# Gate and up matmul pairs on two alternating sets of PSUM banks, with new places for their readers on ScalarE and VectorE

**Trace summary.** How to read it: one execution, slowest core, us unless ns; L and a number is a source line. 1 busy time by engine, 2 the same in 40 slices (tenths; PEclk the granted TensorE clock), 3 DMA queues, 4 the chain that set the end, 5 groups by cost and what they waited for, 6 DMA issues and landing times.

```text
span 737.9 us, 8822 instructions
## 1 busy us (share of the span) xinstructions
PE 524.1 (71%) x2113; PEld 303.1 (41%) x2113; DVE 572.7 (78%) x1402; ACT 427.7 (58%) x1394; POOL 425.6 (58%) x284
## 2 busy tenths in 40 slices
PE   2504356877888887878787878888787687788542
PEld 1101224453545454535353545445453545364231
DVE  4129997998798989797989898988998899942333
ACT  4524044656676768476767675757673555455452
POOL 0073865768577676749585858584868485431100
PEclk9856587999899999899999999989998989889785
DMA  4553133515152435225251616160606020202001
GB/s 107 110 111 50 47 73 82 105 49 107 47 102 66 94 76 101 69 65 103 54 115 45 125 39 129 35 134 13 141 18 137 1 57 1 57 1 58 14 1 29
DMA packets 205716, 51.06 MB, mean 69 GB/s; under 512 B 163169, under 2 KB 205409, under 8 KB 205665
## 3 DMA queue, kind: packets, MB, share of 16 engines
q1 hardware_dynamic: 205664, 50.50, 32.3%
HBM read 27.93 MB, written 22.54 MB: 68 GB/s over the span
## 4 chain that ended last, share of the span: by engine, by line
DVE 43%; PE 19%; ACT 16%; issue 9%; POOL 7%; SPq 3%; DMA 3%; DVEq 0%; ACTq 0%; POOLq 0%
DVE states L847 8%; DVE ws_prod L831 7%; DVE scan_bank L836 6%; DVE outer_bank L838 6%; ACT zz L488 4%; PE ps_p L339 4%; PE ps_g L353 4%; ACT rr L488 4%; PE ps_h L367 3%; PE ps_z L398 2%; DVE xq L870 2%; POOL qs_prod L705 2%; DVE scan_bank L802 2%; POOL wu_rows L691 2%; DVE rs L807 2%
## 5 line engine op out<-in xcount | busy, mean ns | idle before, releaser
L705 POOL TENSOR_TENSOR qs_prod<-states,qn_rows 128x2048 f32<-128x2048 f32 x32 | 145.3, 4550 | 23.3 <-DVE states L847 23.3
L847 DVE TENSOR_TENSOR states<-states,outer_bank 128x128 f32<-128x128 f32 x512 | 145.0, 283 | 9.8
L339 PE MATMUL ps_p<-qs_prod,ident 128*128 128x256 f32 x512 | 123.1, 395 | 41.4 <-POOL qs_prod L705 28.0
L339 PEld LDWEIGHTS ps_p<-qs_prod,ident 128*128 128x128 f32 x512 | 98.3, 197 | 69.2 <-POOL qs_prod L705 28.6
L656 POOL TENSOR_TENSOR wu_rows<-raw,rs 128x512 f32<-128x512 f32 x16 | 23.3, 1454 | 158.0 <-DVE nmean_rs L799 122.3
L836 DVE TENSOR_REDUCE scan_bank<-ws_prod 128x64 f32<-128x576 f32 x128 | 97.1, 758 | 3.3
L831 DVE TENSOR_TENSOR ws_prod<-scan_bank,states 128x512 f32<-128x512 f32 x128 | 88.2, 689 | 4.5
L838 DVE TENSOR_TENSOR outer_bank<-scan_bank,kb_rows 128x512 f32<-128x512 f32 x128 | 89.1, 696 | 2.9
L348 PE MATMUL ps_g<-yT,wg 128*128 128x512 f32 x128 | 72.0, 646 | 23.6 <-ACT pool_gate L504 21.0
L353 PE MATMUL ps_g<-yT,wu 128*128 128x512 f32 x128 | 76.1, 680 | 16.4 <-DVE act L879 16.4
L697 POOL TENSOR_TENSOR act<-pool_gate,pool_up 128x512 f32<-128x512 f32 x32 | 41.0, 1282 | 47.4 <-ACT pool_up L505 26.7
(11 more groups left out here) (106 smaller groups left out, 1081.6 us busy)
## 6 DMA issues: line engine op xcount, KB each, us to landing
d_qkv<-qkvT SPq DMA_DIRECT2D x48, 256.0 KB, 4.7
raw<-d_qkv SPq DMA_DIRECT2D x32, 384.0 KB, 3.6
xa<-in_L_attn_hidden_states SPq DMA_DIRECT2D x64, 64.0 KB, 2.2
d_o<-o_lane SPq DMA_DIRECT2D x16, 256.0 KB, 2.2
xr<-in_L_attn_hidden_states SPq DMA_DIRECT2D x64, 64.0 KB, 2.1
oT<-d_o SPq DMA_DIRECT2D x16, 256.0 KB, 3.5
out<-yout SPq DMA_DIRECT2D x64, 64.0 KB, 3.1
d_stat<-ssT SPq DMA_DIRECT2D x32, 32.0 KB, 1.9
```

What stands on the lines that cost most here:

```text
L339: last = mm(ps_o, ident[:], qs_prod[half][:, k, :], start=(k == 0), stop=(k == DK - 1))
L705: tt(qs_prod[half][:].rearrange("p k (t s v) -> p t s v k", s=SL, v=DK), states[:, t0:t0 + HALF].rearrange("p t (s v k) -> p t s v k", s=S ...
L847: V.tensor_tensor(states[:, t0 + i, :], states[:, (t0 + i - 1) % T, :], outer[:, i, :], ALU.subtract).then_inc(scan_ok, 1)
```

**Starting point.**

| what | value |
|---|---|
| time, median of 3 runs | 737.56 us (732.42 to 738.24) |
| profiled execution: its own time | 739.58 us |
| profiled execution: span | 737.9 us |
| VectorE (DVE) busy | 572.7 us, 78% |
| TensorE (PE) busy | 524.1 us, 71% |
| ScalarE (ACT) busy | 427.7 us, 58% |
| GpSimd (POOL) busy | 425.6 us, 58% |
| mean granted TensorE clock | 0.889 |

**Task.**

```
x = rmsnorm(hidden, ln1); q, k = l2norm(silu(x @ Wq)), l2norm(silu(x @ Wk))
v = silu(x @ Wv); beta = sigmoid(x @ Wb)
for each token t:                        # the scan, state S is 8 x 8 for each head
    S = S + beta[t] * outer(k[t], v[t] - S^T k[t]);  o[t] = S^T q[t]
h = hidden + o @ Wo
y = rmsnorm(h, ln2)
h = h + (silu(y @ Wg) * (y @ Wu)) @ Wd   # Wg, Wu: 128 x 512, Wd: 512 x 128
w1 = layernorm(hidden + h)
out = layernorm(w1 + fp8(w1 / iscale) * iscale @ (W8 * wscale)^T + bias)
```

**Patch.** Pairs 0 and 2 keep `ps_g[0]` and `ps_g[1]`; pairs 1 and 3 use `ps_x` for the gate and `ps_p` for the up product. PE issues the four pairs one behind the other, ahead of the output projection of segment s-1 and of the transposes of the quantised data; before, pair 2 stood between these two and pair 3 behind the transposes. The other users of `ps_x` and `ps_p` get waits on the readers of the pairs. On ACT the copy of `ssT` goes first, gates 0 and 1 stand ahead of the store values `yout`, gates 2 and 3 right behind them, and the scaling `xn` moves from ahead of all gates to a place behind the squares of h. On DVE the products move from behind slots 43 and 45 to behind slots 33 and 36, and the slots of the quantisation and of the pair sums move by up to three places.

```diff
-QUANT_SLOTS = (26, 27, 30, 33, 38)
-GATED_SLOTS = (43, 45)
-PAIR_SLOT = 32
+QUANT_SLOTS = (26, 28, 31, 34, 37)
+GATED_SLOTS = (33, 36)
+PAIR_SLOT = 29
+        gate_up_banks = (ps_g, (ps_x, ps_p))
 # sum_read_out
+                if half == 0:
+                    wait(pe, act_ok, done(n - 1) * VC)
 # gate_up
                 if c == 0:
                     pe.wait_ge(yT_ok, n + 1)
                     wait(pe, act_ok, n * VC)
+                elif c == 1:
+                    wait(pe, ssT_ok, done(n + 5))
+                    wait(pe, o_ok, done(n + 2) * 2)
                 else:
-                    pe.wait_ge(silu_ok, n * FC + c)
-                mm(ps_g[0][:], wg[:, c * P:(c + 1) * P], yT[:], start=True, stop=True)
-                if 0 < c <= PC:
-                    pe.wait_ge(up_ok, n * PC + c)
-                elif c > PC:
-                    pe.wait_ge(act_ok, n * VC + c - PC)
-                mm(ps_g[1][:], wu[:, c * P:(c + 1) * P], yT[:], start=True, stop=True).then_inc(gu_ok, 1)
+                    pe.wait_ge(silu_ok, n * FC + c - 1)
+                    pe.wait_ge(up_ok, n * PC + c - 1)
+                to_gate, to_up = gate_up_banks[c % 2]
+                mm(to_gate[:], wg[:, c * P:(c + 1) * P], yT[:], start=True, stop=True)
+                mm(to_up[:], wu[:, c * P:(c + 1) * P], yT[:], start=True, stop=True).then_inc(gu_ok, 1)
 # project
+                elif i == 1:
+                    wait(pe, act_ok, done(n - 4) * VC)
 # order on PE
+                    wait(pe, silu_ok, done(s - 2) * FC)
                     transposes(ps_x, xn, ident, xtr_ok)
...
                 if has(-2):
-                    gate_up(s - 2, 0)
-                if has(-2):
-                    gate_up(s - 2, 1)
+                    for c in range(FC):
+                        gate_up(s - 2, c)
                 if has(-1):
                     ...
                     add(ps_h, xr[1 - par], True)
                 if has(-1):
                     attention_out(s - 1)
-                if has(-2):
-                    gate_up(s - 2, 2)
                 if has(-3):
+                    wait(pe, silu_ok, done(s - 1) * FC)
                     pe.wait_ge(quant_ok, (s - 3) * 5 + 5)
                     wait(pe, ssT_ok, done(s + 3))
                     wait(pe, xqT_ok, s - 3)
                     transposes(ps_q, xq, identh, xqtr_ok)
-                if has(-2):
-                    gate_up(s - 2, 3)
 # silu_gate on ACT, for c >= PC
-                    wait(sc, act_ok, n * VC + max(c - 1 - PC, 0))
-                    activation(gate[c % 2][:], ps_g[0][:], ACT.Silu).then_inc(silu_ok, 1)
+                    wait(sc, act_ok, (n - 1) * VC + c + 1 - PC)
+                    activation(gate[c % 2][:], from_gate[:], ACT.Silu).then_inc(silu_ok, 1)
 # order on ACT, before:  xs, yout, ssT, xn, gate 0, gate 1, h, hh, gate 2, xqT, xx, gate 3, rr
 # order on ACT, after:   xs, ssT, gate 0, gate 1, yout, gate 2, gate 3, h, hh, xn, xqT, xx, rr
 # gated on DVE
-                    V.tensor_tensor(act[:, c, :], gate[c % 2][:], ps_g[1][:],
+                    V.tensor_tensor(act[:, c, :], gate[c % 2][:], gate_up_banks[c % 2][1][:],
                                     ALU.mult).then_inc(act_ok, 1)
```

More of the change, by code:

```diff
@@ L501, in silu_gate @@
                 sc.wait_ge(gu_ok, n * FC + c + 1)
+                from_gate, from_up = gate_up_banks[c % 2]
                 if c < PC:
                     wait(sc, pool_act_ok, (n - 1) * PC + c + 1)
-                    activation(pool_gate[c][:], ps_g[0][:], ACT.Silu).then_inc(silu_ok, 1)
-                    activation(pool_up[c][:], ps_g[1][:], ACT.Copy).then_inc(up_ok, 1)
-                else:
-                    wait(sc, act_ok, n * VC + max(c - 1 - PC, 0))
-                    activation(gate[c % 2][:], ps_g[0][:], ACT.Silu).then_inc(silu_ok, 1)
+                    activation(pool_gate[c][:], from_gate[:], ACT.Silu).then_inc(silu_ok, 1)
+                    activation(pool_up[c][:], from_up[:], ACT.Copy).then_inc(up_ok, 1)
+                else:
+                    wait(sc, act_ok, (n - 1) * VC + c + 1 - PC)
+                    activation(gate[c % 2][:], from_gate[:], ACT.Silu).then_inc(silu_ok, 1)
             sc.wait_ge(init_ok, 3)
@@ L569, in body @@
                                scale=isc_inv[:, 0:1]).then_inc(xs_ok, 1)
+                if has(2):
+                    sc.wait_ge(ssp_ok, s + 3)
+                    activation(ssT[P // 2:P, :], ps_x[P // 2:P, :], ACT.Copy).then_inc(ssT_ok, 1)
+                if has(-2):
+                    silu_gate(s - 2, 0)
+                if has(-2):
+                    silu_gate(s - 2, 1)
                 if has(-4):
@@ L573, in body @@
                     tiles(ACT.Identity, yout, tok_h, scale_of=rs_r, bias_of=nmean_rs[:, J:2 * J]).then_inc(yout_ok, 1)
[L574 to L580, removed]
                 if has(-2):
-                    silu_gate(s - 2, 0)
+                    silu_gate(s - 2, 2)
                 if has(-2):
-                    silu_gate(s - 2, 1)
+                    silu_gate(s - 2, 3)
                 if has(-1):
@@ L594, in body @@
                     tiles(ACT.Square, hh, h, accum=sumsq[:, COL_H:COL_H + J], scale=RMS).then_inc(ssh_ok, 1)
-                if has(-2):
-                    silu_gate(s - 2, 2)
+                if has(3):
+                    sc.wait_ge(norm_ok, (s + 4) * NORM_OPS)
+                    wait(sc, xtr_ok, s + 3)
+                    tiles(ACT.Copy, xn, xa[1 - par], scale_of=rs_x).then_inc(xn_ok, 1)
                 if has(-3):
@@ L604, in body @@
                     tiles(ACT.Square, xx, xa[par], accum=sumsq[:, COL_X:COL_X + J], scale=RMS).then_inc(ssx_ok, 1)
-                if has(-2):
-                    silu_gate(s - 2, 3)
                 if has(-3):
```

**Predicted.** A loop from norm to norm, not the busiest engine DVE (33.54 us), bounds the 37.69 us iteration; 7.1 - 3.2 - 2.0 = 1.9 us less, times 14 = 27 us, filling and draining unchanged, gives 711 us, range 700 to 728 us.

**Outcome.** The edit saved 3.3% of the run time.

The changed kernel takes 711.68 us (median of 4 runs, 710.24 to 713.01) against 736.44 us of the kernel before beside it (732.42 to 738.24): a ratio of 0.967, 95% interval 0.962 to 0.972. Two further comparisons on other chips gave 0.963 (0.957 to 0.968) and 0.966 (0.962 to 0.970).

What follows compares the result with a forecast made beforehand.

Steps and rivals of the forecast that it cites:

- 1.9 us less in each of 14 iterations: Iterations with scan and feed-forward together: xq to linear shortened, less xq's later end, 7.1 - 3.2 - 2.0 = 1.9 us each.
- a loop sets the period: Norm on DVE, xq, transposes, linear, rr, down product, zz, next norm: 37.69 us an iteration, with DVE busy 33.54 us.
- this loop still sets the period afterwards: After the change, the loop from norm to norm was to take 35.8 us, still above DVE's 33.54 us of work.
- The stretch from xq to the end of linear: Transposes, xqT, the addition and linear: 7.1 us before, estimated at 3.0 to 3.5 us, with 3.2 us in the sum.
- The delay of xq: On DVE, both products (1.4 us) ahead of xq, xq one slot earlier (0.6 us), gate 2 wait 1.2 us: 2.0 us later.
- The wait for gate 2: DVE waiting behind slot 33, since yout stands ahead of that gate: about 1.2 us.
- Linear to the next norm: From the end of linear to the next norm on DVE: was to stay at 6.6 us.
- 14 x 1.9 = 27 us: Whole gain, from fourteen iterations with scan and feed-forward together; filling and draining left unchanged.
- late gates that stall VectorE inside the scan ahead of xq: Gates 2 and 3 several microseconds after slots 33 and 36: stall over 4 us, iterations about 1 us longer, 750 us.

**Why the prediction was right.**

The prediction said 711 us, from 1.9 us less in each of 14 iterations; measured were 711.68 us. The main cause of the gain is that gate and up pair 3 no longer stands between the quantised data (xq) and the linear layer, waiting for VectorE's product 2. From the end of xq to the end of the linear layer the kernel before took 7.1 us and the changed one 2.8 us in one iteration and 2.1 us in the one ahead of it. This is read from the traces of the two kernels; no run moved pair 3 by itself.

- **The loop.** It was said that a loop sets the period, and not the busiest engine: from the norm on VectorE through xq, the linear layer and the down product to zz, ScalarE's squares of the feed-forward sum, and back to the norm. The trace of before agrees: in an iteration VectorE idles 1.9 us for gate 3, which came from the held pair, and 0.9 us for zz. It was also said that this loop still sets the period afterwards, at 35.8 us. There the number came out (35.4 and 35.7 us) and the mechanism only in part. In the changed kernel the norm waits for zz in four of ten iterations, for 0.2 to 0.3 us, each time behind a down product at lowered clock. In the other six it does not wait, and the period is VectorE's own order, with 33.0 us of work and 1.1 us of waiting for gate 2 in 35.4 us.
- **How far one step reaches.** In the kernel before with only VectorE's products put earlier, product 2 by four slots and product 3 by two, the waits named above were gone and the kernel took 728.3 us against 740.4 us beside it. But its full iterations were on average no shorter than the usual 37.7 us, since VectorE now waited up to 3.6 us for ScalarE's scaled data; most of that gain lies where the pipeline fills and drains. So the wait for product 2 held the loop of before, and to end it was not enough for a shorter period.
- **The terms.** The stretch from xq to the end of linear was put at 3.2 us and measured 2.8 us. Of the 7.1 us before, 1.6 us were the wait for product 2, and behind it up product 3 and the addition took 2.08 and 1.57 us, at a granted clock of 0.62 from there to the linear layer, where each takes 1.02 us at 1.00; the prediction had the first length in its sum and gave no reason for it. The delay of xq was put at 2.0 us and measured 1.4 us (25.34 against 23.95 us from the norm). The wait for gate 2 in it was put at 1.2 us and measured 1.1 us, so that the work was put too large; a part of it is that the five rounding steps took 3.6 us in this iteration (0.44 + 1.17 + 0.42 + 0.71 + 0.88) and 3.8 us before (0.42 + 0.48 + 0.78 + 0.86 + 1.25). Linear to the next norm was to stay at 6.6 us and took 7.5 us. All of that is the down product, which took 4.72 us at a granted clock of 0.81 instead of 3.79 us: from its end to the norm it is 3.0 us in both kernels. The three misses cancel: 2.0 us less in this iteration, 1.9 us forecast.
- **The whole, and luck.** 14 x 1.9 = 27 us was forecast and 24.8 us measured as medians (28.4 us between the two profiled spans). The parts did not come as forecast. Ten full iterations gave 27.1 us by themselves, 2.7 us each: 2.2 us from the usual iterations, and the rest from three of before that took 39.6 to 41.5 us in its profile, less two shorter ones. Ahead of them 3.1 us were gained. Behind them 1.9 us were lost, where two more iterations of 1.9 us gain had been counted. There, VectorE waits 3.1 and 4.7 us for gate 2, and one rounding step takes 3.73 us instead of 0.7 us beside GpSimd's 4.55 us read-out product. That the total is so near is luck.
- **Each part is needed.** With all pairs in one set of banks and the rest changed, the kernel took 753.7 us, slower than the 740.4 us of before. With VectorE's old slots and the rest changed it took 723.75 us, with full iterations of 37.5 us, since the down product then waited for product 3. With the output projection put back between pairs 1 and 2 it took 820.4 us. For moving xn (the scaled input of the next projection) on ScalarE no difference is shown: put back, 712.4 us against 710.4 us.
- **The way it could have gone wrong.** The text named late gates that stall VectorE inside the scan ahead of xq by over 4 us, at 750 us. The kernel with the projection between the pairs shows that way: a stall of 6.7 us at gate 2 and 820.4 us. It was priced too low, for more came with the stall. The addition and the projection took 1.8 us more behind TensorE's idle time, at half the clock, and the last rounding step took 2.4 to 3.8 us beside GpSimd's read-out product instead of 0.9 us.
- **What holds it now.** With product 2 one slot later VectorE's wait for gate 2 is gone, and ten iterations take 354.9 us against 355.3 us in one pair of profiles and 360.4 us against 355.8 us in another. With products at slots 34 and 37 and xn back ahead of the gates, it cost 8 us (718.5 against 710.4 us): TensorE then waited 2.2 us for GpSimd's read-out product, and the 16 sums behind it took 5.41 us instead of 3.72 us. No kernel tried was shown to beat the changed one. How much of the 2.4 us that VectorE is not busy in an iteration each of these neighbouring loops holds stays open.

**What to carry to other kernels.**

When a pipeline's period is longer than its busiest engine's work, follow the loop and cut it where one engine waits for another inside another engine's order. Here a second set of banks paid only together with slots for the readers, early enough for what follows and late enough for their data. Then look for the next loop: here others stood within 1 or 2 us, so that one kernel with its worst wait removed had the same average period, and one more good-looking step cost 8 us. Judge a step by the length of the full iterations as well as by the whole time, since filling and draining can gain or lose as much. Ask of every reordering which idle time it makes on TensorE, since the work behind it can run slower as well.

**What the runs showed of the hardware that was not expected.**

- **TensorE's clock behind a short idle time.** After 2.62 us of idling an addition of 1.02 us took 1.99 us and a projection of 1.05 us took 1.87 us, at a granted clock of 0.52, which is near 1.2 GHz, where it had been 1.00, that is 2.4 GHz, in the stretch before. After 2.22 us of idling in another kernel, 16 sums took 5.41 us instead of 3.72 us. The length of the idle time alone does not decide it. In each of the ten full iterations of the changed kernel TensorE idles 2.8 us ahead of the transposes of xq. From their start to the end of the down product it was then 5.6 us in four of the ten and 7.0 to 7.3 us in six. In the kernel before with earlier products, a wait of 2.35 us was followed by sums of 5.21 us, and one of 2.36 us in the next iteration by sums of 3.72 us.
- **VectorE beside GpSimd.** A rounding step with both inputs in SBUF takes 0.7 us elsewhere and 3.73 us when it starts 1.4 us into GpSimd's read-out product, which ran from 607.76 to 612.31; the step ended at 612.85, so 0.54 us after it. The scan's own operations, none of which has two inputs in SBUF, show no such lengths in the same stretches (the reduce stays at 0.76 us). The Trainium skill, page "SBUF — State Buffer", section "SBUF: two separate sides", says that a VectorE instruction with two SBUF inputs and a GpSimd instruction that reads SBUF share a port pair, which the one that starts first holds for its whole instruction while the other blocks; this trace agrees, with 3.73 us against 0.7 us.
